# Set-up of a fused cross-attention and expert kernel: first eight key blocks in two sweeps, mask spread earlier, key copies on two engines

**Profile.** One profiled execution on the slowest core, in us unless ns is written; L12 is line 12 of the kernel. 1 busy time (PEld: TensorE's weight loads), 2 busy tenths in 40 slices (PEclk: granted clock), 3 DMA queues, 4 the chain that ended last, 5 costly groups with the idle time before them and its releaser, 6 DMA issues.

```text
span 560.7 us, 11128 instructions
## 1 busy us (share of the span) xinstructions
PE 528.1 (94%) x3392; PEld 418.3 (75%) x3392; DVE 454.3 (81%) x1062; ACT 327.1 (58%) x599; POOL 318.7 (57%) x314
## 2 busy tenths in 40 slices
PE   7989999999999999999999985898999999999996
PEld 4666887887887877878878844786878778787774
DVE  4799887888878878878888798669797797977865
ACT  3567666656756756666666654534645546455463
POOL 3556647647656656666666644645646556455561
PEclk9999999999999999999999998799999999999999
DMA  8131011001101101101100300000000000000001
GB/s 261 41 122 38 7 34 39 22 17 37 33 5 37 37 0 37 37 0 37 37 0 28 119 1 1 1 1 1 2 19 4 15 19 0 19 0 19 19 0 39
DMA packets 10502, 16.62 MB, mean 30 GB/s; under 512 B 1714, under 2 KB 5874, under 8 KB 10354
## 3 DMA queue, kind: packets, MB, share of 16 engines
q1 hardware_dynamic: 9840, 15.05, 8.6%
q10 hardware_dynamic: 642, 1.32, 0.7%
HBM read 14.27 MB, written 2.10 MB: 29 GB/s over the span
## 4 chain that ended last, share of the span: by engine, by line
PE 69%; DVE 17%; issue 6%; POOL 3%; ACT 2%; DMA 1%; DVEq 1%; ACTq 0%; POOLq 0%
PE bank L438 14%; PE bank L440 14%; PE bank L439 14%; PE bank L479 9%; PE bank L499 8%; PE bank L488 5%; DVE keys L1218 4%; PE bank L692 2%; DVE picked L1195 1%; DVE r_lo L940 1%; PE bank L537 1%; PE bank L529 1%; DVE craw L1230 1%; DVE marked L1190 1%; ACT probs L798 1%
## 5 line engine op out<-in xcount | busy, mean ns | idle before, releaser
L412 POOL TENSOR_TENSOR r_lo<-keys,r_hi 128x512 fp32r<-128x512 f32 (+1 forms) x69 | 89.4, 1299 | 84.9 <-ACT r_hi L768 84.9
L940 DVE TENSOR_TENSOR r_lo<-bank,r_hi 128x512 fp32r<-128x512 f32 x128 | 79.5, 683 | 35.2 <-ACT r_hi L768 35.2
L768 ACT ACTIVATE r_hi<-bank 128x512 fp32r<-128x512 f32 (+1 forms) x136 | 70.8, 603 | 62.9 <-PE bank L499 53.2
L342 POOL TENSOR_TENSOR probs<-probs,inv 128x512 f32<-128x512 f32 x62 | 64.5, 1062 | 74.8 <-DVE inv L1034 74.8
L334 POOL TENSOR_TENSOR probs<-probs,row_max 128x512 f32<-128x512 f32 x62 | 64.8, 1046 | 47.2 <-DVE row_max L1018 47.2
L438 PE MATMUL bank<-ct_hi,m_hi 128*128 128x256 f32 x256 | 76.0, 297 | 1.9 <-DVE m_lo L940 1.2
L768 ACT ACTIVATE keys<-bank 128x512 f32<-128x512 f32 x128 | 72.6, 590 | 7.7 <-PE bank L440 6.0
L438 PE MATMUL bank<-r_hi,b_hi 128*128 128x256 f32 x256 | 73.3, 286 | 0.0
L439 PE MATMUL bank<-r_hi,b_lo 128*128 128x256 f32 x256 | 72.9, 285 | 0.0
L440 PE MATMUL bank<-r_lo,b_hi 128*128 128x256 f32 x256 | 72.7, 284 | 0.0
L440 PE MATMUL bank<-ct_lo,m_hi 128*128 128x256 f32 x256 | 72.2, 282 | 0.0
(11 more groups left out here) (139 smaller groups left out, 1283.3 us busy)
## 6 DMA issues: line engine op xcount, KB each, us to landing
craw<-in_ctx SPq DMA_DIRECT2D x32, 128.0 KB, 2.8
ctr<-in_ctx_t SPq DMA_DIRECT2D x16, 128.0 KB, 2.2
xt<-in_x_t SPq DMA_DIRECT2D x16, 128.0 KB, 2.5
out_x<-craw SPq DMA_DIRECT2D x8, 256.0 KB, 2.0
xall<-in_x SPq DMA_DIRECT2D x1, 1536.0 KB, 6.7
keys<-in_w_gate SPq DMA_DIRECT2D x1, 576.0 KB, 3.5
keys<-in_wk ACTq DMA_DIRECT2D x2, 256.0 KB, 4.4
keys<-in_wq SPq DMA_DIRECT2D x2, 256.0 KB, 4.0
```

Source lines behind the costliest of these rows:

```text
L342: nc.gpsimd.tensor_tensor(part, part, inv[:, 8 * half:8 * half + 8].unsqueeze(2).to_broadcast([P, 8, SEQ]), ALU.mult).then_inc(probs_made, 1)
L412: nc.gpsimd.tensor_tensor(hid_lo[0:rows, at], hid[0:rows, at], hid_hi[0:rows, at], ALU.subtract).then_inc(hid_lo_made, 1)
L768: copy = lambda dst, src: nc.scalar.activation(dst, src, ACT.Copy)
L940: sub = lambda dst, a, b: nc.vector.tensor_tensor(dst, a, b, ALU.subtract)
```

**Starting point.**

- time, median of 3: 561.25 us (561.11 to 561.52)
- profiled execution: 562.57 us, span 560.7 us
- busy: PE, DVE, ACT, GpSimd: 528.1, 454.3, 327.1, 318.7 us
- granted TensorE clock, mean: 0.991

**Computes.**

```python
q = (query @ Wq.T).reshape(batch, seq, 16, 64)
k = (key @ Wk.T).reshape(batch, seq, 16, 64)
v = (value @ Wv.T).reshape(batch, seq, 16, 64)
weights = jnp.einsum('bqhd,bkhd->bhqk', q, k) * scale
weights = weights + reweight[:, None, None, :] + causal
weights = jax.nn.softmax(weights, axis=-1)
out = jnp.einsum('bhqk,bkhd->bqhd', weights, v).reshape(batch, seq, -1) @ Wo.T + bo
...
x = x + attention(layernorm(x), ctx, ctx, mask)
h = layernorm(x)
x = x + routed_experts(h, top_k=2, scale=2.5) + (silu(h @ ws_gate) * (h @ ws_up)) @ ws_down
```

**Modification.** Three things in the set-up. (1) The mask rows are spread right behind the weight products, in bank 3, and VectorE adds them to the causal mask ahead of the four m_lo. (2) Key blocks 0 to 3 are made in two sweeps over banks 0 to 3: first everything that needs m_hi alone (even heads, then odd heads, each as soon as its m_hi is there), then the products with m_lo; blocks 4 to 7 follow in banks 4 to 7, whole, once all m_lo are made. No block waits for a copy any more. (3) Of the eight copies out of PSUM, ScalarE keeps blocks 0, 2, 4, 5, 7 and VectorE takes 1 and 3 ahead of the statistics and 6 behind them, ahead of find_no_key and deviations. The wait for the mask ahead of group 1's keys is now that of head 6 in the first sweep.

```diff
--- before.py
+++ after.py
@@ -60,7 +60,7 @@
         acc = bank[7]
         first_key_bank = [bank[4], bank[7], bank[0], bank[1]]
         b_bank = [bank[2], bank[3], bank[4], bank[7]]
-        spread_mask = [bank[4], bank[0], bank[1], bank[2]]
+        spread_mask = [bank[3], bank[0], bank[1], bank[2]]
 
 
         xall = sb("xall", [P, PAIRS, P])
@@ -543,21 +543,31 @@
                 pe.wait_ge(wq_made, half + 1)
                 two_banks(bank[4:8], 2 * half, wk_s, wq_c, m_done)
 
+            pe.wait_ge(consts_made, 2)
+            pe.wait_ge(mask_neg_made, 1)
+            spread_mask_rows(0)
             pe.wait_ge(ct_lo_made, 1)
-            for j in range(8):
-                if j % 4 == 0:
-                    pe.wait_ge(m_lo_made, j // 2 + 2)
-                if j == 4:
-                    pe.wait_ge(consts_made, 2)
-                    pe.wait_ge(mask_neg_made, 1)
-                    spread_mask_rows(0)
-                at_least(pe, keys_copied, j - 3)
-                project_keys(0, j, bank[j % 4])
+            for c in range(2):
+                pe.wait_ge(m_hi_made, c + 1)
+                for h in heads_of(c):
+                    if h == 6:
+                        pe.wait_ge(mask_made, 1)
+                    part = bank[h // 2][:, c * GT:(c + 1) * GT]
+                    nc.tensor.matmul(part, m_hi[:, h, :], ct_hi[:, 0], start=(c == 0), stop=False)
+                    nc.tensor.matmul(part, m_hi[:, h, :], ct_lo[:, 0], start=False, stop=False)
+            pe.wait_ge(m_lo_made, 2)
+            for h in range(8):
+                last = nc.tensor.matmul(bank[h // 2][:, h % 2 * GT:(h % 2 + 1) * GT], m_lo[:, h, :], ct_hi[:, 0],
+                                        start=False, stop=(h % 2 == 1))
+                if h % 2:
+                    last.then_inc(keys_done, 1)
+            pe.wait_ge(m_lo_made, 4)
+            for j in range(4, 8):
+                project_keys(0, j, bank[j])
             pe.wait_ge(keys_copied, 8)
             pe.wait_ge(xt_landed[0], 16)
             scores(0, 0)
             pe.wait_ge(ct_lo_made, 2)
-            pe.wait_ge(mask_made, 1)
             for j in range(4):
                 project_keys(1, j, first_key_bank[j])
             pe.wait_ge(wv_in, 16)
@@ -819,8 +829,8 @@
 
             misc = bank[6]
             act.wait_ge(mask_neg_made, 1)
-            for j in range(8):
-                keys_out(0, 0, j, bank[j % 4])
+            for j in (0, 2, 4, 5, 7):
+                keys_out(0, 0, j, bank[j])
             for j in range(4):
                 keys_out(1, 1, j, first_key_bank[j])
                 if j in (1, 2):
@@ -994,6 +1004,11 @@
                                         tri[:].unsqueeze(1).to_broadcast([P, 8, SEQ]), ALU.add
                                         ).then_inc(mask_made, 1)
 
+            def first_keys_out(j):
+                dve.wait_ge(keys_done, j + 1)
+                nc.vector.tensor_copy(keys[:, 0, 2 * j:2 * j + 2, :].rearrange("p h t -> p (h t)"), bank[j][:]
+                                      ).then_inc(keys_copied, 1)
+
             def find_no_key(c):
 
                 dve.wait_ge(mask_made, c + 1)
@@ -1096,13 +1111,16 @@
             dve.wait_ge(mask_in, 16)
             nc.vector.tensor_scalar(mask_neg, mask_u8, -1.0, -MASKED, ALU.add, ALU.mult
                                     ).then_inc(mask_neg_made, 1)
+            dve.wait_ge(consts_made, 4)
+            spread_out(0)
             for c in range(4):
                 m_low(c)
-            dve.wait_ge(consts_made, 4)
-            spread_out(0)
+            first_keys_out(1)
+            first_keys_out(3)
             dve.wait_ge(x_first_in, 16)
             statistics(0, (0, 1))
             statistics(0, (2, 3))
+            first_keys_out(6)
             find_no_key(0)
             deviations(0)
             for half in range(2):
```

**Estimate beforehand.** The prediction took the set-up's end, with GpSimd's queue up to the first shifts ending last, as the bound: PE's 0.9 us lie off the path and about 0.3 to 0.4 us are added, giving 561.6 us, range 560.3 to 562.5.

**Outcome.** New time over old: 1.0026, so close to no change.

The changed kernel is slower. It took 563.57 us (median of 22 runs, 561.94 to 564.68) against 562.58 us (median of 22 runs, 561.05 to 563.66) for the kernel before in the same comparison; the ratio is 1.0026 with a 95% interval of 1.0018 to 1.0034, which is 1.0 to 1.9 us. The profiled execution took 563.64 us with a span of 561.8 us; both profiles have a mean granted clock of 0.991.

What follows compares the result with a forecast made beforehand.

Steps and rivals of the forecast that it cites:

- the base: Whole kernel: the time of the kernel before that the forecast started from, 561.25 us.
- The set-up's mechanism: Set-up: first score 0.9 us earlier but off the path; GpSimd ends last, its rstd behind DVE's copy of key block 6.
- Its size: Set-up's end: the later second exponential, 23.5 against 23.16 us, adds about 0.3 to 0.4 us to the time.
- The step that failed is the first: Whole kernel: the change acts only ahead of the first score, loops untouched, so it gives what the set-up's end moves, once.
- The strongest way to the other side: Set-up: if GpSimd's delay is hidden, the first score's 0.9 us come through in part or whole; time 560.4 us.

**Why the prediction was partly right and the time wrong.**

The time was forecast as 561.6 us, no change that counts; it came out 563.57 us, 0.26% above the kernel before and above the range. At the same granted clock the change cost 0.91 us. About 0.32 us of it arose in the set-up: DVE's copy of key block 6 stands ahead of the layer norm's statistics, so that GpSimd's queue starts 0.7 us late. The rest, about 0.58 us, came from two instructions of the unchanged code behind, one on ScalarE (0.20 us) and one on DVE (0.38 us), that were issued late once the number of instructions ahead of them had changed.

Of the 1.97 us between forecast and result, 1.33 us are the base (561.25 against 562.58 us) and 0.64 us the difference (0.35 forecast, 0.99 measured between the medians).

**The set-up's mechanism was right.** (rstd is the layer norm's reciprocal deviation; a shift subtracts the row maximum ahead of the exponential.) The forecast said that PE would gain 0.9 us up to the first score but that the score isn't what ends last: GpSimd is, because its rstd waits for DVE's statistics, these now stand behind DVE's copy of key block 6, and GpSimd makes rstd, the context split and two fills in one unbroken stretch ahead of the first shift. Measured: first score 17.18 us (forecast 17.1; 17.97 before), copy of block 6 ended at 16.51 (16.25), rstd at 17.87 (17.7), first shift 21.43 (21.2), second exponential 23.66 (23.5). With block 6 copied by ScalarE and all else of the change kept, rstd came at 16.92 us and the kernel took 561.8 us, ratio 0.9984 to the kernel before (interval 0.997 to 0.9997). With rstd left late and only the context split moved behind the first shift, the first inverse came as early (14.26 us behind the mask conversion, against 15.53). And the kernel before, given nothing of the change but a late rstd, had its first shift, second exponential and first inverse within 0.02 us of the changed kernel's.

**Its size was right.** Forecast 0.3 to 0.4 us. Counted from the end of the mask conversion (the key mask turned from uint8 to bf16), the last thing on DVE that the change leaves where it was, the first inverse is 0.31 us later (15.53 against 15.22; a second execution of each gave 15.52 against 15.19, 0.33). The profiles differ by 0.50 us there, but 0.19 of that is where the conversion ended in the two executions, and that moved by 0.49 us between two executions of one kernel.

**The step that failed is the first:** that the loops behind are untouched, and that the change can therefore only move the set-up's end, once. The code of the loops was the same, but it stood at another place behind three instructions more on DVE and three fewer on ScalarE, and two stretches appeared in which an engine whose releaser was done issued nothing. On ScalarE an exponential near 50 us came 0.35 us late, of which about 0.2 us stayed: from the second inverse to the sixth, that is across it, the three profiles with the late exponential took 38.47 to 38.50 us and four of the five others 38.30 to 38.32. On DVE the last product of the experts came 0.38 us late (1.23 us of idle against 0.85) and all of it stayed, as the rest hangs on it. Both came again in a second profile. Three idle-time memsets on DVE in the otherwise unchanged kernel brought the 0.38 us back without anything else (1.24 us of idle; at clock 0.991 the kernel took 0.36 us more). With two or one DVE instruction more, in two other kernels, the 0.38 us didn't show. The one with a single reduction more is the fifth of the others above: it took 38.49 us, 0.17 us of it in another late issue, on DVE near 39 us. ScalarE's 0.35 us showed in all three profiles with three of its instructions fewer and in none of the others, with two fewer or none; no run moved ScalarE's queue by itself, so there the place is inferred. Together 0.58 us, nearly twice what the set-up lost. Two kernels whose set-ups took the same time (14.29 and 14.26 us from the conversion to the first inverse), one without both late issues and one with both, took 561.80 and 562.44 us at clock 0.991.

The trace also holds the packets that load instructions, and one of them moves with the late issues. An 8 KB packet starts 0.65 or 0.66 us behind the start of the last product in all four profiles with 0.38 us more of idle there, and 1.10 to 1.88 us behind it in the four others. Another, at 44.9 to 45.9 us in the five profiles without the late exponential, is at 51.2 to 52.4 us in the three with it. So the late issues go with the place where an engine's next instructions are loaded; that the loading holds the engine up is inferred from this.

The Trainium skill's page "Runtime: NRT & Kernel Launch", section "Instruction fetch mechanics", says that instructions are streamed to an engine in blocks of 256, that crossing into the next is mostly hidden, and that a taken branch out of the loaded window stalls the engine. The trace has instruction packets of 16 and 8 KB, and the late issues of 0.35 and 0.38 us move with the count of instructions, as either event would; which of the two it is, if it is one of them, the runs don't show.

**Sum.** 0.32 in the set-up, 0.20 behind ScalarE's late exponential, 0.38 ahead of the last product: 0.90 us. Executions at the same granted clock, 0.991, differ by 0.91 us (563.54 against 562.63). The ratio of all runs puts it at 1.0 to 1.9 us, and the means at 1.47 us (563.65 against 562.19). The rest over 0.90 lies in how many executions of each ran at which clock: 8 of the 22 of the kernel before took 561.52 us or less, where its executions at 0.994 lie, and 1 of the 22 of the changed one ran at 0.994. How much of this mix is the change's doing and how much chance isn't shown, but in part the trace shows a way. In the changed kernel PE idles 0.7 and 0.6 us near 25 and 26 us, until ScalarE's key copy and DVE's b_lo release it; from 24 to 26 us it was busy 0.77 and 0.88 us in two executions, against 1.86 us in the kernel before. In the second of these the granted clock fell after these gaps to 0.50, the lower of its two levels (1.2 GHz and not 2.4), from 27 to 29 us. That execution had a mean clock of 0.988, as had 4 of the 22 (563.74 us, 0.20 above those at 0.991) and none of the 31 of the kernel before. That the fall was the same in these four isn't shown. The forecast has no term for the clock.

**The base was off too.** The forecast started from 561.25 us, the median of three runs that lay together at the kernel's quick end. Over 22 runs the same kernel's median is 562.58 us: executions at a mean granted clock of 0.991 took 1.5 us more than those at 0.994 (562.63 against 561.11), and up to 560 us the profiles at 0.991 show the clock below full speed between 340 and 370 us only (0.83 there). The profiled execution of the kernel before had taken 562.57 us and said so. A difference forecast from a profile should have been added to that, and the range should have held both bases: with 0.35 us more they give 561.6 and 562.9 us. Even so it would have ended 0.6 us below the result.

**The strongest way to the other side** was named as GpSimd's delay being hidden, so that the first score's gain of 0.9 us comes through. With block 6 copied by ScalarE the delay was gone, and at clock 0.991 that kernel was 0.83 us quicker than the kernel before.

**What to carry to other kernels.**

When work is moved ahead on the busiest engine, ask which other engine's queue ends last at the next meeting point, and which single producer that queue waits for: one copy of 0.6 us, with 0.53 us of waiting for its block, set ahead of the statistics cancelled a gain of 0.8 us on PE. Put the small operation that a long serial queue waits for ahead of such a copy, or give the copy to another engine; here giving it to ScalarE was measured, and no run put it behind the statistics on DVE. And a change of three instructions in a set-up can bring late issues of 0.4 us hundreds of microseconds later; two profiles laid side by side instruction by instruction show such a step at once, where their sums do not.

**What the runs showed of the hardware.**

The same DVE instruction, released by the same product, started with 0.04 us or 0.42 us of issue ahead of it. It was 0.42 us in all four profiles with three DVE instructions more in the set-up, some 540 us earlier, in one of which they were memsets that nothing waited for; it was 0.04 us with none, one or two more.

A wait row can name a releaser that had long been done: ScalarE's 1.92 us "for the shift" held 0.45 us that came after the shift's end (0.09 us in the kernel before), and only the shift's own row shows it.

The end of DVE's mask conversion moved from 9.41 to 9.90 us between two executions of one kernel, while the 15.2 us behind it repeated within 0.03 us. The conversion of the same 2x2048 elements took 1.21 us in four profiles and 1.74 or 1.75 us in four. In these GpSimd's ct_lo was still running when it began (until 8.82 us against 8.15 in the second execution of the kernel before) and itself took 1.06 to 1.26 us; in the others ct_lo took 0.72 or 0.73 us and had ended before. That the overlap is the cause was not tested.
